# A four-layer graph network on eight cores: a new order of the pieces on four engines, and the values' bias added where the attention result is split

## The diff under test

It does four things. (1) The lists of all four engines get another order. (2) The constant row goes: `bias_rows`, both `const_row` and the waits on them are taken out, `plus_const` adds `bo` alone, and `out_hi` and `out_lo` add the bias `bv` to the attention result while they split it. (3) In the head the filler matmuls read a zeroed tile that VectorE sets, so they don't wait for the identity, ten instead of nine run before `g0`; `y_high` is cut in `y_high` (high weights, needs only the high part) and `y_mixed` (low weights); each half of batch 0's transposed input has a semaphore of its own. (4) `attn_out` is cut by the contraction index `d`, and stands at other places: `attn_out(1, 0, *)` now runs before `values(7, *)`. The two stores of batch 0 wait for separate semaphores.

```diff
@@ splitting the attention result
-                copy(OT[b][:, H, gr, cq], ps[:, out_bank(m), cq]).then_inc(ot_h, 1)
+                nc.scalar.activation(OT[b][:, H, gr, cq], ps[:, out_bank(m), cq], ACT.Identity,
+                                     bias=cols[:, BV, gr:gr + 1]).then_inc(ot_h, 1)
...
-                TT(OT[b][:, L, gr, cq], ps[:, out_bank(m), cq], f32(OT[b][:, H, gr, cq]), ALU.subtract).then_inc(ot_l, 1)
+                STT(OT[b][:, L, gr, cq], ps[:, out_bank(m), cq], cols[:, BV, gr:gr + 1], f32(OT[b][:, H, gr, cq]),
+                    ALU.add, ALU.subtract).then_inc(ot_l, 1)
@@ the constant row
-                for d in range(DT):
-                    ins = mm(ps[:, CROW_BANK, 0:D], bvb[:, d, :], sto[:, d, :], start=d == 0, stop=d == DT - 1)
-                ins.then_inc(crow_ps, 1)
...
-                    ins = pool.tensor_tensor(x3[b][:, s], x3[b][:, s], crow, ALU.add)
+                    ins = pool.tensor_tensor(x3[b][:, s], x3[b][:, s], bo_row, ALU.add)
@@ TensorE
             def busy(times):
                 for _ in range(times):
-                    mm(ps[:, CROW_BANK, 0:P], ident[:, :], ident[:, :], start=True, stop=True)
+                    mm(ps[:, WARM_BANK, 0:P], warm, warm, start=True, stop=True)
...
             def y_high(b, d):
                 if d == 0 and b == 0:
-                    pe.wait_ge(setup_l, 1)
+                    pe.wait_ge(setup_h, 1)
...
-                    mm(ps[:, 4 * b + 2 + q, :], w[:, L, d, c], HTS[b][:, H, d], start=False, stop=False)
+            def y_mixed(b, d):
+                if d == 0 and b == 0:
+                    pe.wait_ge(setup_l, 1)
+                for q in range(DT):
+                    c = slice(q * P, (q + 1) * P)
+                    mm(ps[:, 4 * b + 2 + q, :], W["g0"][:, L, d, c], HTS[b][:, H, d], start=False, stop=False)
...
-            def attn_out(b, c):
-                pe.wait_ge(ot_l, 4 * b + 3 + c)
+            def attn_out(b, c, d):
+                pe.wait_ge(ot_l, 4 * b + 2 * d + c + 1)
...
+                for u in range(2):
+                    rows = slice((2 * c + u) * P, (2 * c + u + 1) * P)
+                    ins = mm3(tiles[:, u], OT[b][:, H, d, rows], OT[b][:, L, d, rows], W["wo"][:, H, d], W["wo"][:, L, d],
+                              d == 0 and (u == 0 or b == c == 1), d == DT - 1, True)
@@ one stretch of TensorE's list (all four lists change in this manner)
             o_of(0, 0)
             o_of(0, 1)
+            o_of(0, 2)
+            o_of(0, 3)
+            y_low(1, 0)
             y_low(1, 1)
-            o_of(0, 2)
             squares(0)
-            o_of(0, 3)
+            flag()
             gram(1, 0)
             gram(1, 1)
-            flag()
             gram(1, 2)
             gram(1, 3)
             values_0(1, 0)
-            values_0(1, 1)
             lo_words = flag_value()
             t_of(0)
+            values_0(1, 1)
+            o1_of(0, 0)
+            o1_of(0, 1)
             o_of(1, 0)
             o_of(1, 1)
-            o1_of(0, 0)
-            o1_of(0, 1)
-            squares(1)
-            const_row()
             o_of(1, 2)
             o_of(1, 3)
+            squares(1)
@@ VectorE's list, attention
-            masked(8)
+            prob_copy(0)
+            inverted(2)
+            qk_lo(0, 3)
+            masked(8)
+            masked(9)
+            inverted(3)
+            prob_copy(1)
             x3_norm(1, 0)
             x3_norm(1, 1)
@@ VectorE's list, end
             prob_copy(31)
-            out_lo(6)
-            x4_add(0, 1)
-            x4_variance(0, 1)
-            out_lo(7)
-            x4_norm(0, 1)
             x4_add(1, 0)
             x4_variance(1, 0)
+            out_lo(7)
             x4_add(1, 1)
+            x4_variance(1, 1)
             x4_norm(1, 0)
-            x4_variance(1, 1)
             x4_norm(1, 1)
```

More of the change, by code:

```diff
@@ L298, in store @@
                 for tiles in (half(0), half(1)) if b == 0 else (half(0), slice(2, 3), slice(3, 4)):
-                    sp.wait_ge(x4_r[b], tiles.stop)
+                    if b == 0 and tiles.start == 0:
+                        sp.wait_ge(x4_gp, 1)
+                    else:
+                        sp.wait_ge(x4_r[b], tiles.stop - (2 if b == 0 else 0))
                     settle(sp)
@@ L429, in _ @@
             x1_norm(0, 1)
+            plus_bias(0, 0)
+            plus_bias(0, 1)
             squares(1, 0)
-            plus_bias(0, 0)
             squares(1, 1)
+            rstd_of(1, 0, 0)
             all_squares(1)
-            plus_bias(0, 1)
-            rstd_of(1, 0, 0)
+            rstd_of(1, 0, 1)
             row_norms(1)
-            rstd_of(1, 0, 1)
             rstd_of(0, 1, 0)
+            wq_scaled()
             rstd_of(0, 1, 1)
+            direct_low("wk")
+            direct_low("wv")
             x1_norm(1, 0)
@@ L695, in _ @@
             first_h(0, 1)
+            a_hi(0, 0, 0)
+            centred_squares(0, 1, 0)
+            a_hi(0, 0, 1)
+            direct_hi("wv")
             centred_squares(0, 1, 1)
-            a_hi(0, 0, 0)
-            a_hi(0, 0, 1)
+            direct_hi("wo")
             x1s_hi(1, 0)
             x1s_hi(1, 1)
+            r_tanh(0, 0, 0)
             t_hi(1, 0)
+            r_tanh(0, 0, 1)
+            z_tanh(0, 0, 0)
             t_hi(1, 1)
-            r_tanh(0, 0, 0)
-            r_tanh(0, 0, 1)
             centred_squares(1, 1, 0)
@@ L720, in _ @@
             hn_hi(0, 0, 1)
+            a_hi(1, 0, 1)
             a_hi(0, 1, 0)
+            r_tanh(1, 0, 0)
+            z_tanh(1, 0, 0)
             a_hi(0, 1, 1)
[L723 to L727, removed]
             r_tanh(1, 0, 1)
[L729 to L732, removed]
             hv_tanh(1, 0, 0)
             hv_tanh(1, 0, 1)
+            r_tanh(0, 1, 0)
+            h_hi(1, 0, 0)
+            z_tanh(1, 0, 1)
+            r_tanh(0, 1, 1)
             z_tanh(0, 1, 0)
             z_tanh(0, 1, 1)
-            h_hi(1, 0, 0)
             h_hi(1, 0, 1)
+            hn_hi(1, 0, 0)
             hv_tanh(0, 1, 0)
+            hn_hi(1, 0, 1)
+            a_hi(1, 1, 0)
             hv_tanh(0, 1, 1)
-            hn_hi(1, 0, 0)
-            hn_hi(1, 0, 1)
+            a_hi(1, 1, 1)
+            r_tanh(1, 1, 0)
+            hn_hi(0, 1, 0)
             h_hi(0, 1, 0)
+            hn_hi(0, 1, 1)
+            r_tanh(1, 1, 1)
+            a_hi(0, 2, 0)
             h_hi(0, 1, 1)
[L745 to L749, removed]
+            direct_hi("wq")
             a_hi(0, 2, 1)
[L751 to L754, removed]
             z_tanh(1, 1, 0)
-            z_tanh(1, 1, 1)
             hv_tanh(1, 1, 0)
             hv_tanh(1, 1, 1)
+            z_tanh(1, 1, 1)
+            r_tanh(0, 2, 0)
+            hn_hi(1, 1, 0)
+            r_tanh(0, 2, 1)
+            hn_hi(1, 1, 1)
             z_tanh(0, 2, 0)
+            h_hi(1, 1, 0)
+            hv_tanh(0, 2, 0)
             z_tanh(0, 2, 1)
-            h_hi(1, 1, 0)
+            a_hi(1, 2, 0)
+            hv_tanh(0, 2, 1)
+            a_hi(1, 2, 1)
             h_hi(1, 1, 1)
[L763 to L768, removed]
             r_tanh(1, 2, 0)
@@ L827, in _ @@
             exponential(28)
+            prob_copy(11)
+            out_hi(1)
             exponential(29)
-            prob_copy(10)
+            prob_copy(12)
+            exponential(30)
+            exponential(31)
             qk_hi(1, 3)
-            exponential(30)
-            prob_copy(11)
-            exponential(31)
+            prob_copy(13)
             exponential(32)
             exponential(33)
[L836 to L839, removed]
             exponential(34)
             exponential(35)
+            prob_copy(14)
             exponential(36)
-            prob_copy(14)
-            v_copy(1, 1)
-            exponential(37)
-            exponential(38)
-            prob_copy(15)
-            exponential(39)
-            out_hi(2)
-            prob_copy(16)
-            exponential(40)
-            exponential(41)
-            prob_copy(17)
-            exponential(42)
+            out_hi(2)
+            prob_copy(15)
+            exponential(37)
+            v_copy(1, 0)
+            exponential(38)
+            prob_copy(16)
+            exponential(39)
+            exponential(40)
+            prob_copy(17)
+            exponential(41)
+            exponential(42)
+            v_copy(1, 1)
             exponential(43)
+            exponential(44)
             prob_copy(18)
-            exponential(44)
             exponential(45)
@@ L1627, in o1_of @@
                         ins.then_inc(o1_ps[b], 1)
-            def const_row():
-                pe.wait_ge(bv_r, 1)
-                pe.wait_ge(w3_in, 16 * 2)
-                pe.wait_ge(tile_l[0], T_AT + 2)
-                for d in range(DT):
-                    ins = mm(ps[:, CROW_BANK, 0:D], bvb[:, d, :], sto[:, d, :], start=d == 0, stop=d == DT - 1)
-                ins.then_inc(crow_ps, 1)
             def first_hT(b, c):
@@ L1831, in _ @@
```

(194 more changed lines are left out.)

490 lines of the change are left out of this document (236 added, 254 removed).

## The program it belongs to

```python
x = _layernorm(x + L0(x, adj))   # rel = adj.T * (x Wq^T)(x Wk^T)^T, rows / their norm, rel @ (x Wv^T)
x = _layernorm(x + L1(x, adj))   # D^-1/2 adj D^-1/2 (x W) + bias
x = _layernorm(x + L2(x, adj))   # three steps of a gated update (z, r, hv), a = adj @ h
x = _layernorm(x + L3(x, adj))   # 8 heads, masked softmax attention

def L3(x, adj):
    q = (x @ Wq + bq); k = (x @ Wk + bk); v = (x @ Wv + bv)     # split in 8 heads of 32
    scores = q k^T / sqrt(32) + (1 - adj) * -1e9
    out = softmax(scores) @ v
    return out @ Wo + bo
```

## Baseline

| | before |
|---|---|
| median of 3 runs | 287.27 us |
| profiled execution, span of its slowest core | 285.6 us |
| cores of that execution | 283.6 to 285.6 us, granted clock 0.979 to 0.993 |
| PE busy | 269.7 us, 94% |
| DVE busy | 214.5 us, 75% |
| ACT busy | 161.5 us, 57% |
| POOL busy | 109.9 us, 38% |
| chain that ended last | PE 78%, DVE 9%, ACT 5%, issue 3%, DMA 2%, POOL 1% |

### Profiler output for the unedited kernel

The page is one execution under the profiler, slowest core; times in us unless marked ns, Lnnn a source line. Parts: engine busy times, 40 slices in busy tenths (PEclk is TensorE's granted clock), DMA queues, the critical chain, the costliest instruction groups (busy, mean ns, idle before and its releaser), DMA issues.

```text
span 285.6 us, 4799 instructions; the slowest of 8 cores (283.6 to 285.6 us)
## 1 busy us (share of the span) xinstructions
PE 269.7 (94%) x1644; PEld 216.4 (76%) x1644; DVE 214.5 (75%) x512; ACT 161.5 (57%) x347; POOL 109.9 (38%) x137
## 2 busy tenths in 40 slices
PE   6999999889999999999999999998999999999990
PEld 6988877778888888887888877785777787666770
DVE  0376889979577649793375948989999969998774
ACT  1276876175347361472423612539898979998510
POOL 1015699825720057000000002005685555876631
PEclk9999999989999999999999999999899999999996
DMA  6999200000000000000000000058931743810022
GB/s 174 282 339 303 101 21 0 2 0 0 0 2 1 0 3 0 0 0 2 0 0 2 0 0 0 2 119 191 201 81 36 168 94 84 184 32 3 0 76 73
DMA packets 7944, 18.41 MB, mean 64 GB/s; under 512 B 1520, under 2 KB 1776, under 8 KB 7664
## 3 DMA queue, kind: packets, MB, share of 16 engines
q1 hardware_dynamic: 7920, 18.10, 24.5%
HBM read 8.66 MB, written 1.05 MB: 34 GB/s over the span
## 4 chain that ended last, share of the span: by engine, by line
PE 78%; DVE 9%; ACT 5%; issue 3%; DMA 2%; POOL 1%; POOLq 0%; DVEq 0%
PE ps L1496 15%; PE ps L1498 14%; PE ps L1497 14%; PE ps L1755 10%; PE ps L1519 9%; PE ps L1772 5%; PE ps L1743 5%; DMA sc<-in_w 2%; ACT sc L632 1%; DVE ra L1007 1%; PE ps L1692 1%; PE ps L1541 1%; DVE fa L1002 1%; PE ps L1547 1%; ACT fa L577 1%
## 5 line engine op out<-in xcount | busy, mean ns | idle before, releaser
L405 POOL TENSOR_SCALAR sc<-sc,rsum 128x512 f32<-128x512 f32 x64 | 43.4, 698 | 23.9 <-DVE rsum L1137 23.8
L344 POOL TENSOR_TENSOR rstd<-veps,mhalf 128x2 f32<-128x2 f32 x16 | 12.0, 753 | 103.5 <-DVE veps L1096 88.4
L632 ACT ACTIVATE sc<-sc,nmax 128x512 f32<-128x512 f32 x64 | 45.9, 721 | 0.9 <-DVE nmax L1131 0.8
L1131 DVE CUSTOM_DVE_ANT_0 sc<-ps,mask 128x512 f32<-128x512 f32 x64 | 42.0, 683 | 1.0 <-issue 0.4
L1755 PE MATMUL ps<-ident,sc 128*128 128x128 f32 x256 | 36.1, 280 | 0.7 <-ACT fa L639 0.6
L1755 PEld LDWEIGHTS ps<-ident,sc 128*128 128x128 f32 x256 | 29.5, 143 | 9.1 <-POOL sc L405 3.6
L987 DVE TENSOR_TENSOR ra<-ps,ra 128x512 fp32r<-128x512 f32 x20 | 13.6, 689 | 27.1 <-ACT ra L555 27.0
L1519 PE MATMUL ps<-adjT,ra 128*128 128x512 f32 x128 | 31.6, 399 | 0.6 <-DVE ra L1045 0.5
L1519 PEld LDWEIGHTS ps<-adjT,ra 128*128 128x128 f32 x128 | 23.7, 188 | 6.9 <-DVE ra L1045 1.0
L555 ACT CAST ra<-ps 128x512 fp32r<-128x512 f32 x20 | 11.5, 585 | 25.1 <-PE ps L1519 24.2
L1496 PE MATMUL ps<-ra 128*128 128x256 f32 (+2 forms) x56 | 19.3, 363 | 1.2 <-DVE nmax L1131 0.9
(11 more groups left out here) (197 smaller groups left out, 694.6 us busy)
## 6 DMA issues: line engine op xcount, KB each, us to landing
ra<-ra SPq DMA_DIRECT2D x32, 128.0 KB, 2.4
adjT<-ra SPq DMA_DIRECT2D x32, 128.0 KB, 2.4
sc<-in_w_T SPq DMA_DIRECT2D x3, 512.0 KB, 13.9
adj_n<-in_adj SPq DMA_DIRECT2D x1, 1024.0 KB, 9.9
fa<-in_x SPq DMA_DIRECT2D x2, 512.0 KB, 15.9
mask<-in_adj_T SPq DMA_DIRECT2D x1, 1024.0 KB, 17.8
mask<-in_qkv SPq DMA_DIRECT2D x1, 768.0 KB, 4.5
out<-xn SPq DMA_DIRECT2D x3, 256.0 KB, 2.0
```

The source lines that it names most:

```text
L405: pool.tensor_scalar(SC[:, s % RING], SC[:, s % RING], rsum[:, s:s + 1], 1.0, ALU.mult, ALU.mult).then_inc(nrm, 1)
L632: nc.scalar.activation(SC[:, s % RING], SC[:, s % RING], ACT.Exp, bias=nmax[:, s:s + 1], scale=-1.0, accum_out=esum[:, s:s + 1]).then_inc( ...
L1131: nc.vector.tensor_tensor_reduce(out=SC[:, s % RING], in0=ps[:, scores_of(g) + u], in1=mask[:, 2 * pair + u], scale=-1.0, scalar=3.0e38, o ...
```

## A guess before measuring

TensorE was taken to bound the kernel from 30 us to the last matmul; 1.8 + 2.0 + 1.7 - 0.4 - 1.0 = 4.1 us gained gave 283.2 us, range 280.4 to 287.2.

## Measured

The kernel now needs 7.9% more time.

| | before | after |
|---|---|---|
| median | 287.54 us | 310.52 us |
| ratio | | 1.079 (95% interval 1.074 to 1.084) |
| profiled execution | span 285.6 us | 309.75 us, span 307.7 us |
| granted TensorE clock, by core | 0.979 to 0.993 | 0.864 to 0.877 |
| TensorE busy | 269.7 us | 288.9 us |

The changed kernel is 23 us slower, and each core's TensorE ran at a mean clock of 0.87.

A forecast was written before the change was run, and what follows sets the result against it.

The forecast's parts named there:

- The constant row, counted as 1.8 us off: On TensorE's chain of waits: removing four matmuls (1.35 us) and about 0.5 us of operand waiting saves 1.8 us.
- A third of the idle time and half of the clock loss back, 2.0 us: Three 15 us TensorE stretches: other batches' work recovers part of 3.5 us idle and 1.65 us clock loss, 2.0 us.
- The first 11 us, counted as nothing: Head of the kernel: weight loads, fourteen filler matmuls and pass count stay, so no gain was counted.
- The tail, counted as 1.7 us off less 0.4 us of waiting: Tail: batch 1's earlier first-half projection saves 1.7 us; TensorE waits some 0.4 us for the last values' split.
- The score stage, 1 us of new waits: Score stage, VectorE and ScalarE nearly full: new order may win or lose about 1 us; 1 us charged.
- The rival: Score-stage stalls lower TensorE's clock, head pieces wait for loads: 1.7 us loss, 289 us; chance of slower 0.11.

## Looking back

### Why the prediction was wrong

The prediction was 283.2 us, a gain of 1.4%, with a range of 280.4 to 287.2; measured were 310.5 us, 7.9% slower. The direction failed, and the 23 us have two parts, measured apart. Two steps failed above all: that the new order can only fill gaps of TensorE in layers 0 and 1 (it opened new ones), and that its clock in the gated layer could be put at nothing (it was 0.81).

**The main cause.** About 15 us are a granted TensorE clock of 0.81. In the profile of the changed kernel all eight cores have it from 77 to 238 us, where the kernel before ran at 1.00 up to 190 us; the sum of the prediction had no term for this stretch. With it a 128x512 matmul follows the last one after 0.262 us instead of 0.2335. The same kernel took 310.7 us in executions in which at least one pair of cores had it, and 295.2 and 296.9 us in those on the same chip in which none had: 14.7 us. The other part, 8 to 9 us, is the time that remains without it: 295.2 and 296.9 us on eight cores, 294.5 and 296.1 us on two, against 287.5 us. Most of that, some 6 us, is lost in layers 0 and 1: with these two layers alone put back in the old order on all four engines the kernel took 289.9 us.

**What stops TensorE in layers 0 and 1.** The new GpSimd list has two weight sums ahead of the degree roots and runs without a gap from 21.3 to 34.7 us. The new VectorE list sets batch 1's low input parts behind the adjacency's low part, the roots and the bias columns. Two subtractions of 128x1024 that had taken 1.22 us each beside a GpSimd that was idle or worked on 128x4 words took 2.31 us each beside one at work on 128x512 words, and TensorE worked 0.57 us from 31 to 36 us where it had worked 4.71. Behind the stop the clock fell: from 36 to 46 us it was 0.67 instead of 1.00, and TensorE, busy throughout, did 36 matmuls instead of 50. With only batch 1's two low input parts put back ahead of that crowd the kernel took 292.1 us on the chip on which the changed kernel took 295 to 297 us without the 0.81 clock. That is 3.9 us for these two places; TensorE then works 2.02 us from 31 to 36 us and has a clock of 0.83 from 36 to 46 us, so the stop is shortened and not gone.

**What brings the 0.81 clock stays open.** The theory was that the stops do. For it: with the two low parts put back, the clock appeared in none of 8 executions, against 9 of 11 with the change whole (0 of 4 against 3 of 5 on the chip that ran both, too few to exclude chance); and a stop of 8.5 us added to the kernel before brought it in one execution of 5, where the kernel before had it in none of 29. Against it: the new order of layers 0 and 1 followed by the old order of the rest kept the stops and had it in none of 4 executions; and with everything in the old order but the rest of the change kept, it came in 3 of 5. So the new order is not necessary for it, and its stops were not sufficient. The constant row's removal alone showed it in none of 10, which leaves the zeroed filler tile and the split of the first product, alone or together with the row; no run tried them. The chip is not excluded as a part of it either: one chip had the clock in 1 of 17 executions of four variants, and the changed kernel itself was not timed on it, another in 6 of 14 of three. It comes in pairs of cores and did not appear in 2 executions on two cores. The rows fit what the Trainium skill says, page "TensorE: Matmul & The Clock Gate", Part 1: a peak-current limiter takes TensorE to 13/16 of its clock (0.8125) when three or more cores of a die run dense matmuls. Where that page lets it take a whole die, executions here had two cores of a die at 0.87 and the other two at 0.97; and where three cores with dense matmuls bring the limit on by that page, the kernel before kept all eight at it, TensorE busy 115.8 of 116 us from 74 to 190 us on the profiled core, with a clock of 1.00, and had cores at 0.87 in none of 29 executions. In both the measurement decides. Which of these kernels comes under it was not to be derived from their profiles. That the 0.81 is this limiter is argued from the value and the core counts; no run shows it.

**The constant row, counted as 1.8 us off.** Missed, with the sign wrong. Taken out alone it made the kernel 0.5% slower, 288.2 against 287.1 us. Its four matmuls (1.35 us) and their wait (0.5 us) stood on the chain, but in a gap in which TensorE waited another 0.8 us for VectorE's normalised rows anyway; without them that wait is 2.7 us in all, as much as the three together, and the clock falls behind it (0.89 instead of 1.00 from 60 to 75 us on all eight cores). The step that failed was to read a piece on the chain as time that its removal returns, without asking what ends the next wait.

**A third of the idle time and half of the clock loss back, 2.0 us.** Missed. From 23 to 84 us TensorE was idle 61 - 57.2 = 3.8 us before and 61 - 50.4 = 10.6 us after, and its clock from 30 to 75 us was 0.85 to 0.89 on the eight cores. The clock loss to be won back, 1.65 us, was read from core 6, the slowest; the seven other cores of the same execution ran at 1.00 from 30 to 75 us and had none to give back. The forecast treated a new order as something that can only fill gaps of TensorE; it did not look at what the GpSimd and VectorE lists, each with its own pieces moved, do to each other.

**The first 11 us, counted as nothing.** Nearly right. The first matmul of `y_high` starts at 10.1 us instead of 10.7: 0.6 us early, and lost again by 31 us.

**The tail, counted as 1.7 us off less 0.4 us of waiting.** Right. From the start of the last matmul to the end of the span it takes 6.6 us instead of 8.1, and TensorE's wait for the split of the last values is 0.2 us. The profiles of the variants agree: 8.1 to 8.3 us in the three with the old tail, 6.5 to 6.6 us in the three others with the new one. The first half of batch 1 is added 3.4 us before the last matmul starts, as the prediction had it.

**The score stage, 1 us of new waits.** Not at fault in the profile with the 0.81 clock: from 240 to 300 us TensorE is busy 59.6 of 60 us after. In the profile without that clock the slowest core, 294.8 us against 289.4 to 293.0 of the others, has one more stretch at half clock, at the start of attention:

```profile
200.00:210.00 10.00, 10.00 (x30) 6.92 (x30) 6.91 (x23) 5.65 (x15) 3.76 (x6) 0.50 0.78 167
```

Before, the slowest core had a clock of 0.87 there. The wait that was not foreseen lies before it, in the gated layer, where the transposes of the new state wait 2.9 us for VectorE when layers 0 and 1 are in the old order. It is the largest new wait of that kernel, which in spite of its better tail takes 289.9 us and not under 287.5.

**The rival.** The prediction named as the way to slower that copies and split-outs stall TensorE in the score stage, where its clock falls for two or three more stretches of 5 us, and that earlier bias columns and weight sums wait for loads in the head: 289 us. In the head it had the right place and pieces, and it had the stall that takes the clock down as a mechanism, but in the score stage and far too small (1.25 us a stretch, for which it gave no row). It had the wrong resource: the pieces did not wait for loads but for each other, GpSimd against VectorE.

### What to carry to other kernels

A new order is a change to every engine's list at once: before trusting it, walk the stretch with most movement on the engines that are not the bottleneck, and allow operations with two SBUF inputs on VectorE up to twice their time wherever GpSimd is busy beside them (here 2.31 for 1.22 us). Work in a gap of the bottleneck can be free; taking it out returned nothing here and cost 0.5%, as the clock fell behind the longer gap. Read a clock loss on all cores before counting on it: the slowest core alone can have it. When a small edit moves a kernel by 5% or more, look at the granted clock by core before looking for waits, and time the kernel often enough to see whether its times come in two groups.

### What was not expected of the hardware

- A third clock level, 0.81, lasting 161 us (77 to 238 us), which in one execution starts on all eight cores at 77 us of each core's own span and in others is limited to pairs of cores: 0.87 on two cores and 0.966 on the two others of the same die.
- At a clock of 0.81 a 128x512 matmul took 12% longer from one to the next (0.262 for 0.2335 us), not 1/0.81 = 23%.
- An operation of VectorE on 128x4 words took 1.25 us beside a busy GpSimd (at 30.45 us after) and 0.17 us beside an idle one (at 21.3 us before).
